# A decoder block on one Trainium2 core: 24 row maxima of cross attention moved into causal attention, the rest spread in pairs

## The chip, the cores and the metric

The kernel runs on one core of a Trainium2 chip. The time is the device time of one execution in microseconds (us); the median of several runs counts. TensorE (PE) multiplies, with its weight loads shown as PEld; VectorE (DVE), ScalarE (ACT) and GpSimd (POOL) do the rest, and SyncE (SP) issues DMAs. Each engine takes its instructions in order and waits on semaphores.

## The reference

One decoder layer on 2048 tokens of 256 channels: x = x + causal attention(layernorm(x)); x = x + cross attention(layernorm(x), context of 1601 tokens); x = x + a quantised feed-forward part with a depthwise convolution. What matters here is the cross attention with 16 heads of 16 channels:

```python
q, k, v = heads(x_q @ Wq.T + bq), heads(x_k @ Wk.T + bk), heads(x_v @ Wv.T + bv)
scores = einsum('bhqw,bhkw->bhqk', q, k) / sqrt(W) - 10000.0 * (1.0 - m)
p = softmax(scores, axis=-1)
h = einsum('bhqk,bhkw->bhqw', p, v)
```

## The kernel before, in words

**Cross attention** (`cross_attention`, from line 1234) works in 16 rounds: four blocks of 512 queries times four groups of four heads. A round has 13 steps, one for each tile of 128 keys. In a step TensorE makes four scores (keys x 512 queries, `score`, L1515), ScalarE takes their exponentials (L1384), and TensorE multiplies the step before by the values, in two halves of eight matmuls (`values`, L1526). The largest score of each query row has to be known before its round begins: it goes into the features of the queries as two more rows. These maxima are computed ahead. A round has NMAX = 52 of them: 48 matmuls of 128 queries by 512 keys (L1491) and four units that hold the last 65 keys for four query tiles (L1495). VectorE reduces each from PSUM (L1412, L1414). `units_of` (L1021) says which units go into a step: four in each, one behind each of the four scores, those of round r + 1 up to step 8 and those of round r + 2 from step 9 on, where TensorE also waits once for `feats_read`. The score of an even head takes rows 0 to 51 of the array and the unit beside it rows 64 to 113, or the other way round, since the units alternate between the halves. The units, the transposes of the query features (step 6, `feats`, L1465, copied by ScalarE at L1344), of the row maxima (step 10, `rows`) and of the round's output (step 2, `outs`) share a ring of four banks of PSUM (`Ring`, L1042). At step 8 VectorE finishes the maxima of the next round (L1421), and GpSimd prepares them. GpSimd also splits the queries into fp16 parts at the head of each round for the features two rounds ahead (L1316).

**Causal attention** (`attend`, L320) runs before, over 16 tiles of 128 queries. Its 43 score groups hold up to four key tiles each; a tile's first group is called opening here. Tiles 11 to 15 open at groups 23, 27, 31, 35 and 39, tile 10 at group 20. In a group TensorE transposes the probabilities (L956), and multiplies the group before by the values in two halves (L970); in an opening group it also makes the next tile's scores (L945 to L948), and VectorE then takes their row maximum (L785) and the residual of the tile before (L792). The values that follow an opening group wait for that residual.

The work of cross attention that is done early (normalising, queries, features, maxima of round 0) is written into this order by hand, in `Plan.write` (L265): `mid` is done between a group's two halves of values, `end` behind the second. Every engine goes through the same lists. All 52 maxima of round 0 are placed from group 14 on, two in each place up to group 19, then one in each, at mid and end, in an opening group only at end; the last stands in group 38. The first LEAD = 16 maxima of round 1 stand behind the last group. For its PSUM the plan deals out banks in turn (L241 to L257): from group 20 on this is the one bank 4 (`aux_ps`), from group 39 on five banks. A user of a bank waits until the reader of the last use is through (`bank` L814, `freed` L419). The features of round 0 are copied twice: into `q_feats`, and, half by half, into `q_wide` (L527), a cleared tile in which the other half of the rows is zero, so that a maximum multiplies all 128 rows.

Of the kernel before, what the change touches and what calls it, by code (L numbers as in the profile page):

```python
# [197 lines left out]
LEAD = 16  # L198
# [31 lines left out]
class Plan:  # L230

    def __init__(self):
        self.mid = {g: [] for g in range(-2, NG + 1)}
# [5 lines left out]
        for g in range(-2, NG + 1):  # L240
# [10 lines left out]
            for kind, n in self.mid[g] + self.end[g]:  # L251
# [13 lines left out]
    def write(self):  # L265
# [26 lines left out]
        add(first_group(13) + 3, "feats1")  # L292
        units = [("max", (0, j)) for j in range(NMAX)]
        for g in range(14, NG):
            opening = g == first_group(GROUP[g][0])
            for where in ((self.end,) if opening else (self.mid, self.end)):
                for n in range(2 if g < first_group(10) else 1):
                    if units:
                        where[g].append(units.pop(0))
                        if not units:  # L300
# [19 lines left out]
def attend(nc, cross, area, x_sb, ident, ident_b, ident_h, ones_f, stats, meanvar, std, rstd, preload, sem, v_steps, p_steps,  # L320
           x, ctx_in, mask, wa, wx, bx, cw, cb, cos, sin, cw_sb, cb_sb):
    with ExitStack() as st:
# [30 lines left out]
        q_wide = over(normed_at, "q_wide", [P, HG, BANK], FP16)  # L353
# [120 lines left out]
        def _(act):  # L474
            def tasks(todo):
                for kind, n in todo:
# [43 lines left out]
                    elif kind == "feats":  # L520
                        act.wait_ge(cross.feats_full, n + 1)
                        both = aux("feats", n).bitcast(FP16).rearrange("p (a n) -> p a n", a=HG // 2)
                        if n == 0:
                            act.wait_ge(wide_clear, 1)
                            for half in range(2):
                                rows = slice(half * HALF_ROWS, half * HALF_ROWS + C_ROW)
                                nc.scalar.activation(q_wide[:].rearrange("p (a b) n -> p b a n", b=2)[rows, half], both[rows], ACT.Copy).then_inc(wide_ready, 1)  # L527
# [38 lines left out]
        def _(pool):  # L566
# [23 lines left out]
            def tasks(todo):  # L590
                for kind, n in todo:
# [19 lines left out]
                    elif kind == "qz":  # L611
                        pool.wait_ge(turn_full, CH * QB)
                        nc.gpsimd.memset(q_wide[:], 0.0).then_inc(wide_clear, 1)
# [13 lines left out]
            for g in range(-1, NG + 1):  # L627
                tasks(PLAN.mid[g])
                tasks(PLAN.end[g])

        @block.vector
        def _(dve):
# [168 lines left out]
            for g, (i, tiles) in enumerate(GROUP):  # L801
                if g == first_group(i):
                    if i + 1 < TILES:
                        row_max(i + 1)
                    if i:
                        residual(i - 1)
                tasks(PLAN.mid[g])
# [5 lines left out]
        def _(pe):  # L813
# [7 lines left out]
            def tasks(todo):  # L821
                for kind, n in todo:
# [86 lines left out]
                    elif kind == "max":  # L909
                        r, j = n  # L910
                        h, t, c = FLAT[j]
                        if j == 0:
                            pe.wait_ge(cross.feats_read, r + 1)
                            pe.wait_ge(kf_copied, KT)
                            pe.wait_ge(wide_ready, 2)
                        half = slice(h % 2 * HALF_ROWS, h % 2 * HALF_ROWS + C_ROW)
                        to, pair = bank("max", n), (r % GROUPS * HG + h) // 2
                        queries, keys = (q_feats[r][half, h // 2, :], key_feats[half, pair, :]) if r else (q_wide[:, h, :], key_feats[:, pair, :])
# [62 lines left out]
            for g, (i, tiles) in enumerate(GROUP):  # L981
# [4 lines left out]
                transposes(g)  # L986
                if g:
# [30 lines left out]
FIRST = [sum(len(slot) for slot in UNITS[:k]) for k in range(STEPS + 1)]  # L1018

def units_of(r, k):  # L1021

    ahead, slot = (2, k - FINISH_STEP - 1) if k > FINISH_STEP else (1, k + STEPS - 1 - FINISH_STEP)
    if r + ahead >= ROUNDS:
        return 0, []
    return r + ahead, list(range(FIRST[slot], FIRST[slot + 1]))

def event_of(r, k):
# [5 lines left out]
    if k == FEATS_STEP and r + 2 < ROUNDS:  # L1035
        return "feats", r + 2
# [5 lines left out]
class Ring:  # L1042

    def __init__(self):
        self.place, self.reads = {}, []
        count = {"max": NMAX + LEAD, "feats": 2, "rows": 1, "out": 0, "wsum": 0}
# [6 lines left out]
        for r in range(ROUNDS):  # L1054
            for k in range(STEPS):
                target, js = units_of(r, k)
                for j in js:
# [176 lines left out]
def cross_attention(nc, cross, area, x_sb, quantiser, preload, stats, ident, ident_h, ones_f, sem, v_steps, w1, w2, w1q, w2q, wmean, wmean_inv, cw_sb, cw_scaled, cw_ready):  # L1234
    with ExitStack() as st:
# [48 lines left out]
        def _(pool):  # L1284
# [29 lines left out]
            for r in range(ROUNDS):  # L1314
                if r + 2 < ROUNDS:
                    splits.split(pool, (r + 2) // GROUPS * QT, (r + 2) % GROUPS, r + 2)  # L1316
# [23 lines left out]
        def _(act):  # L1340
# [36 lines left out]
            for r in range(ROUNDS):  # L1377
                for k in range(STEPS):
# [13 lines left out]
                    if k == FEATS_STEP and r + 2 < ROUNDS:  # L1392
                        feats(r + 2)
# [9 lines left out]
        def _(dve):  # L1403
            def maxes(js, r):
                for j in js:
# [24 lines left out]
            for r in range(ROUNDS):  # L1430
                for k in range(STEPS):
                    target, js = units_of(r, k)
                    maxes(js, target)
# [23 lines left out]
        def _(pe):  # L1457
# [26 lines left out]
            def maxes(js, r):  # L1484

                for j in js:
                    h, t, c = FLAT[j]
# [436 lines left out]
```

## Time and profile before

| | |
|---|---|
| median of 3 runs | 932.23 us (930.95 to 932.41) |
| the profiled execution | 930.88 us, its span 928.9 us |
| TensorE busy | 838.8 us, 90% |
| VectorE busy | 727.9 us, 78% |
| ScalarE busy | 639.8 us, 69% |
| GpSimd busy | 194.3 us, 21% |
| causal attention, groups 20 to 42 | about 185 to 292 us of the span |
| cross attention, 16 rounds | about 310 to 818 us of the span |

A line of the timeline gives start, duration, engine, line, operation, what it writes and reads, and in brackets the idle time of the engine before it and what ended that. Matmuls are pipelined, so one that is shown with 0.39 us can be followed by the next after 0.22. A line of a waits view gives total, times and longest.

### The profile page before, as it was taken

How to read it: one execution, taken by the hardware profiler on the slowest of the kernel's cores; microseconds unless marked ns; L12 is line 12 of the kernel's file. 1: busy time of each engine (PE TensorE's matmuls, PEld its weight loads, DVE VectorE, ACT ScalarE, POOL GpSimd, SP SyncE). 2: the span in 40 equal slices, each digit the busy share in tenths (PEclk: the TensorE clock that was granted, in tenths of full speed). 3: DMA queues.
4: the chain of work that ended last, by engine and by line, in shares of the span. 5: the costliest groups of instructions: out<-in, count | busy, mean ns of one | idle time of the engine just before them, and what ended most of it. 6: DMA issues, size and time to landing. Idle time of an engine off the chain costs nothing. (4 is left out here: it accounts for less than half of the span.)

```text
span 928.9 us, 17988 instructions
## 1 busy us (share of the span) xinstructions
PE 838.8 (90%) x7086; PEld 373.3 (40%) x7086; DVE 727.9 (78%) x1386; ACT 639.8 (69%) x1153; POOL 194.3 (21%) x264
## 2 busy tenths in 40 slices
PE   8989889999798799999999999999999998957666
PEld 5556656555455323222232222222232222325444
DVE  4746754645344789999999999999999997559976
ACT  1223534213222789999999999999999999855783
POOL 2321333000000001033123313331001001611661
PEclk9999999999998889999999999999999998988997
DMA  9000000000000200000000000000000000000002
GB/s 292 24 23 0 2 1 1 1 1 1 0 1 1 91 2 1 2 2 2 2 1 3 2 1 2 2 2 1 2 2 2 2 2 1 2 0 1 1 13 79
DMA packets 8993, 13.29 MB, mean 14 GB/s; under 512 B 1037, under 2 KB 7118, under 8 KB 8654
## 3 DMA queue, kind: packets, MB, share of 16 engines
q1 hardware_dynamic: 8910, 12.15, 3.9%
q8 instruction: 56, 0.92, 0.4%
q14 instruction: 27, 0.22, 0.1%
HBM read 9.92 MB, written 2.10 MB: 13 GB/s over the span
## 5 line engine op out<-in xcount | busy, mean ns | idle before, releaser
L1384 ACT ACTIVATE xprobs<-xs_ps 128x512 f32<-128x512 f32 x819 | 435.9, 597 | 28.1 <-PE xs_ps L1515 14.4
L1412 DVE TENSOR_REDUCE part_max<-m_ps 128x1 f32<-128x512 f32 x704 | 426.6, 678 | 13.6 <-PE m_ps L1491 11.7
L1526 PE MATMUL xo_ps<-xprobs,values_sb 128*32 128x256 f32 (+1 forms) x3328 | 268.8, 394 | 12.2 <-ACT outT L1360 6.9
L1515 PE MATMUL xs_ps<-q_feats,key_feats 52*128 52x512 f16 x819 | 246.4, 386 | 5.6 <-ACT xprobs L1384 4.1
L1491 PE MATMUL m_ps<-key_feats,q_feats 50*128 50x512 f16 x704 | 216.0, 384 | 0.0
L1526 PEld LDWEIGHTS xo_ps<-xprobs,values_sb 128*32 128x32 f32 (+1 forms) x3328 | 67.5, 108 | 150.3 <-ACT xprobs L1384 124.4
L1515 PEld LDWEIGHTS xs_ps<-q_feats,key_feats 52*128 52x128 f16 x819 | 54.2, 94 | 178.1 <-ACT xprobs L1384 142.8
L549 ACT ACTIVATE probsT<-tp 128x512 f32<-128x512 f32 (+3 forms) x43 | 23.4, 544 | 134.0 <-PE tp L956 134.0
L970 PE MATMUL o_ps<-v_sb,probsT 128*128 128x256 f32 x302 | 78.5, 386 | 3.5 <-DVE x_sb L792 3.4
L970 PEld LDWEIGHTS o_ps<-v_sb,probsT 128*128 128x128 f32 x302 | 52.9, 190 | 15.2 <-issue 7.0
L1191 POOL TENSOR_TENSOR normal<-out_sb,xtotal_inv 128x256 f32<-128x256 f32 x16 | 9.9, 619 | 213.3 <-DVE xtotal_inv L1201 213.3
L785 DVE TENSOR_REDUCE neg_row<-s_ps 128x1 f32<-128x129 f32 (+15 forms) x16 | 20.6, 1289 | 43.1 <-PE s_ps L948 43.1
L1656 PE MATMUL h_ps<-xT,w1q 128*128 128x512 f16 (+2 forms) x192 | 36.0, 332 | 19.4 <-DVE conv L1795 16.8
L1491 PEld LDWEIGHTS m_ps<-key_feats,q_feats 50*128 50x128 f16 x704 | 46.2, 93 | 3.5 <-DVE part_max L1412 3.2
L774 DVE TENSOR_REDUCE part_max<-aux_ps 128x1 f32<-128x512 f32 x42 | 28.9, 687 | 17.8 <-PE aux_ps L920 17.7
L1785 POOL TENSOR_TENSOR act_out<-act_out,quant_bc 128x768 f32<-128x768 f32 (+1 forms) x19 | 32.7, 1761 | 43.2 <-ACT quant_bc L1749 43.2
L945 PE MATMUL s_ps<-kT,qT 128*128 128x512 f32 (+4 forms) x86 | 37.0, 511 | 2.8 <-ACT probs L541 2.0
L1288 POOL TENSOR_SCALAR shift<-xneg_max 128x16 f32<-128x16 f32 x15 | 3.0, 203 | 171.6 <-DVE xneg_max L1421 171.6
L948 PE MATMUL s_ps<-kT,qT 128*128 128x512 f32 (+4 forms) x86 | 37.7, 519 | 0.0
L1656 PEld LDWEIGHTS h_ps<-xT,w1q 128*128 128x128 bf16 x192 | 17.5, 103 | 37.5 <-issue 26.8
L1736 ACT ACTIVATE conv<-h_ps,cb_sb,cw_scaled 128x768 f32<-128x768 f32 (+1 forms) x24 | 22.0, 915 | 13.4 <-PE h_ps L1656 13.3
L619 POOL TENSOR_SCALAR shift<-xneg_max 128x16 f32<-128x16 f32 x1 | 0.2, 202 | 125.8 <-DVE xneg_max L780 125.8
(259 smaller groups left out, 1058.4 us busy)
## 6 DMA issues: line engine op xcount, KB each, us to landing
out_dram<-x_sb SPq DMA_DIRECT2D x8, 256.0 KB, 2.1
x_sb<-x_dram SPq DMA_DIRECT2D x3, 512.0 KB, 9.8
cos_sb<-cos_dram SPq DMA_DIRECT2D x4, 256.0 KB, 5.3
sin_sb<-sin_dram SPq DMA_DIRECT2D x4, 256.0 KB, 5.4
ctx_sb<-ctx_in_dram SPq DMA_DIRECT2D x1, 1024.0 KB
q_feats<-max_rows SPq DMA_DIRECT2D x64, 2.0 KB
w1f<-w_dram SPq DMA_DIRECT2D x1, 1024.0 KB, 5.6
w2f<-w_dram SPq DMA_DIRECT2D x1, 1024.0 KB, 7.6
```

Source lines behind the costliest of these rows:

```text
L549: nc.scalar.activation(probsT[:, g % 4, 0:n], tp[g % 2][:, 0:n], ACT.Copy).then_inc(tp_copied, 1)
L774: nc.vector.tensor_reduce(part_max[r][:, t, h, c:c + 1], aux("max", n), AX.X, ALU.max).then_inc(cross.max_read, 1)
L945: nc.tensor.matmul(s_ps[:, cols], q[:, 0, :], kT[:, 0, cols], start=True, stop=False)
L948: last = nc.tensor.matmul(s_ps[:, cols], q[:, 1, :], kT[:, 1, cols], start=False, stop=True)
L970: last = nc.tensor.matmul(o_ps[:, 0:D], probsT[0:k, g % 4, n * P:(n + 1) * P], v_sb[0:k, j, :], start=j == 0, stop=g == THROUGH[i] - 1 and ...
L1384: nc.scalar.activation(probs[n % 2][0:keys, h, :], score_bank(r, k, h)[0:keys, :], ACT.Exp, scale=1.0 / GAIN).then_inc(exps_done, 1)
L1412: nc.vector.tensor_reduce(parts[:, t, h, c:c + 1], bank[:], AX.X, ALU.max).then_inc(max_read, 1)
L1491: last = nc.tensor.matmul(bank[:], q_feats[r % GROUPS][half, h // 2, t * P:(t + 1) * P], key_feats[half, pair, c * BANK:(c + 1) * BANK], s ...
L1515: nc.tensor.matmul(score_bank(r, k, h)[0:keys, :], key_feats[half, (r % GROUPS * HG + h) // 2, k * P:k * P + keys], q_feats[r % GROUPS][ha ...
L1526: last = nc.tensor.matmul(o_ps[h * 32:(h + 1) * 32, cols], values_sb[0:keys, k, g * HG + h, :], probs[n % 2][0:keys, h, cols], start=k == ...
L1656: last = nc.tensor.matmul(h_ps[i % 2][:, lo:hi], w1q[:, c, f * P:(f + 1) * P], xT[part][:, c, a + lo:a + hi], start=c == 0 and part == 0, ...
L1785: nc.gpsimd.tensor_tensor(act_out[:, f, a:e], act_out[:, f, a:e], quant_bc[b % 2][:, 0:e - a], ALU.mult).then_inc(scaled, 1)
```

## The change

- `Plan` gets a third place in a group, `front`, behind the transposes and ahead of the first half of the values. From group 20 on a group that isn't opening has a maximum at front, mid and end. The list of maxima grows by the first IN_ROWS = 24 of round 1; it now reaches group 42.
- The lead behind the last group stays at 16 units, now units 24 to 39 of round 1. LEAD counts 40.
- The features of round 1 are made at group 25 instead of 34, and those of round 2, before in cross attention, at group 38. Round 1 gets a `q_wide` of its own, so two more copies and a clearing (`qz1`, group 23). The splits for round 2 (`qs2`) go to group 27.
- In cross attention the features are made three rounds ahead (SHIFT). The 740 maxima that are left are dealt out in pairs over 191 steps: two pairs in most steps and one in 12 of them, behind the first two scores. The wait for `feats_read` stands at the first unit of a round.

```diff
-LEAD = 16
+IN_ROWS = 24
+LEAD = IN_ROWS + 16
...
-        add(first_group(13) + 3, "feats1")
-        units = [("max", (0, j)) for j in range(NMAX)]
+        add(first_group(11), "qz1")
+        add(first_group(11) + 2, "feats1")
+        add(first_group(12), "qs2")
+        add(first_group(14) + 3, "feats2")
+        units = [("max", (0, j)) for j in range(NMAX)] + [("max", (1, j)) for j in range(IN_ROWS)]
         for g in range(14, NG):
             opening = g == first_group(GROUP[g][0])
-            for where in ((self.end,) if opening else (self.mid, self.end)):
-                for n in range(2 if g < first_group(10) else 1):
+            early = g < first_group(10)
+            for where in ((self.end,) if opening else (self.mid, self.end) if early else (self.front, self.mid, self.end)):
+                for n in range(2 if early else 1):
...
-        lead = [("max", (1, j)) for j in range(LEAD)]
+        lead = [("max", (1, j)) for j in range(IN_ROWS, LEAD)]
...
-                        if n == 0:
-                            act.wait_ge(wide_clear, 1)
+                        if n < 2:
+                            act.wait_ge(wide_clear, n + 1)
                             for half in range(2):
...
-                        queries, keys = (q_feats[r][half, h // 2, :], key_feats[half, pair, :]) if r else (q_wide[:, h, :], key_feats[:, pair, :])
+                        queries, keys = q_wide[r][:, h, :], key_feats[:, pair, :]
...
                 transposes(g)
+                tasks(PLAN.front[g])
                 if g:
                     values(g - 1, 0)
...
-FIRST = [sum(len(slot) for slot in UNITS[:k]) for k in range(STEPS + 1)]
+PAIRS_LEFT = ((ROUNDS - 1) * NMAX - LEAD) // 2
+MAX_STEPS = (ROUNDS - 2) * STEPS + FINISH_STEP + 1
+SHIFT = 3
...
-    ahead, slot = (2, k - FINISH_STEP - 1) if k > FINISH_STEP else (1, k + STEPS - 1 - FINISH_STEP)
-    if r + ahead >= ROUNDS:
-        return 0, []
-    return r + ahead, list(range(FIRST[slot], FIRST[slot + 1]))
+    step = r * STEPS + k
+    if step >= MAX_STEPS:
+        return []
+    first, last = (NMAX + LEAD + 2 * (PAIRS_LEFT * n // MAX_STEPS) for n in (step, step + 1))
+    return [divmod(n, NMAX) for n in range(first, last)]
...
-    if k == FEATS_STEP and r + 2 < ROUNDS:
-        return "feats", r + 2
+    if k == FEATS_STEP and r + SHIFT < ROUNDS:
+        return "feats", r + SHIFT
...
-                    target, js = units_of(r, k)
-                    if js and k == FINISH_STEP + 1:
-                        pe.wait_ge(feats_read, target + 1)
+                    units = units_of(r, k)
                     for h in range(HG):
                         score(r, k, h)
-                        maxes(js[h:h + 1], target)
+                        maxes(units[h:h + 1])
```

## Rows read from the trace of the kernel before

**Rows 1.** Stages: us, busy us (instructions) of PE, PEld, DVE, ACT, POOL, clock, DMA share, GB/s.
```profile
185.30:292.40 107.10, 97.84 (x430) 62.03 (x430) 42.84 (x79) 28.74 (x41) 0.62 (x3) 1.00 0.00 1
...
347.80:753.50 405.70, 395.75 (x4426) 120.29 (x4422) 397.99 (x705) 388.86 (x730) 84.89 (x125) 1.00 0.01 2
```

**Rows 2.** Timeline of ScalarE in cross attention: start, us, line, operation; copies of a round's output.
```profile
441.78 0.60 ACT L1360 ACTIVATE outT<-xo_ps 128x512 f32<-128x512 f32 x1
...
472.95 0.61 ACT L1360 ACTIVATE outT<-xo_ps 128x512 f32<-128x512 f32 x1
```

**Rows 3.** Timeline of TensorE in round 4: two half steps' first score.
```profile
448.04 0.39 PE L1515 MATMUL xs_ps<-q_feats,key_feats 52*128 52x512 f16 x1
...
449.15 0.39 PE L1515 MATMUL xs_ps<-q_feats,key_feats 52*128 52x512 f16 x1
```

**Rows 4.** Waits of TensorE, its weight loads and VectorE, 344 to 760 us: total, times, longest.
```profile
PE m_ps L1471 <- DVE part_max L1412: 2.2, 11, 0.2
...
PEld m_ps L1491 <- DVE part_max L1412: 2.6, 12, 0.2
...
DVE part_max L1412 <- PE m_ps L1491: 5.7, 14, 0.4
```

**Rows 5.** Timeline of VectorE in cross attention: 24 maxima in a row.
```profile
430.64 14.43 DVE L1412 TENSOR_REDUCE part_max<-m_ps 128x1 f32<-128x512 f32 x24
```

**Rows 6.** Timeline of TensorE in causal attention, groups 28 to 30: one bank for the maxima.
```profile
226.68 0.39 PE L920 MATMUL aux_ps<-key_feats,q_wide 128*128 128x512 f16 x1 [0.21 <-DVE part_max L774]
...
227.85 0.39 PE L920 MATMUL aux_ps<-key_feats,q_wide 128*128 128x512 f16 x1
228.08 0.60 PE L956 MATMUL tp<-ident,probs 128*128 128x128 f32 x4
...
229.38 0.38 PE L920 MATMUL aux_ps<-key_feats,q_wide 128*128 128x512 f16 x1
...
230.55 0.39 PE L920 MATMUL aux_ps<-key_feats,q_wide 128*128 128x512 f16 x1
230.77 0.38 PE L956 MATMUL tp<-ident,probs 128*128 128x128 f32 x2
```

**Rows 7.** Timeline of TensorE at the features of round 1 and the maximum behind them.
```profile
260.62 0.61 PE L904 MATMUL aux_ps<-ident_h,q_tok 128*128 128x128 f16 x8
...
262.34 0.39 PE L920 MATMUL aux_ps<-key_feats,q_wide 128*128 128x512 f16 x1 [1.12 <-ACT q_feats L528]
```

**Rows 8.** Groups of instructions of ScalarE, 151 to 155 us: the copies into q_wide.
```profile
L527 ACT ACTIVATE q_wide<-aux_ps 50x1024 f16<-50x1024 f16 x2 | 2.0, 1018 | 2.0 <-PE aux_ps L904 2.0
```

**Rows 9.** Timeline of the last round, which has no maxima: TensorE and ScalarE.
```profile
796.01 0.39 PE L1515 MATMUL xs_ps<-q_feats,key_feats 52*128 52x512 f16 x2
...
796.90 0.39 PE L1515 MATMUL m_ps<-q_feats,key_feats 52*128 52x512 f16 x1
...
797.40 0.61 ACT L1384 ACTIVATE xprobs<-m_ps 128x512 f32<-128x512 f32 x1
...
799.54 0.61 ACT L1384 ACTIVATE xprobs<-m_ps 128x512 f32<-128x512 f32 x1
```

**Rows 10.** Timeline of TensorE in round 4 around the features' transposes.
```profile
454.70 0.39 PE L1515 MATMUL xs_ps<-q_feats,key_feats 52*128 52x512 f16 x1
...
455.50 0.61 PE L1471 MATMUL m_ps<-ident_h,q_tok 128*128 128x128 f16 x8 [0.20 <-DVE part_max L1412]
...
456.83 0.39 PE L1515 MATMUL xs_ps<-q_feats,key_feats 52*128 52x512 f16 x1
```

**Rows 11.** Busy time and granted clock in three stretches; columns as in rows 1.
```profile
322.20:325.60 3.40, 0.04 (x4) 0.01 (x2) 1.51 (x3) 3.37 (x6) 0.00 (x0) 0.75 0.00 0
323.90:330.70 6.80, 5.11 (x32) 1.39 (x33) 2.88 (x5) 5.12 (x10) 0.00 (x0) 0.50 0.00 0
...
842.80:907.50 64.70, 44.68 (x340) 31.12 (x338) 58.20 (x84) 50.55 (x67) 28.57 (x16) 1.00 0.03 10
```

**Rows 12.** Waits of TensorE, 842.8 to 907.5 us: total, times, longest.
```profile
PE t_ps L1676 <- DVE spread L1813: 6.0, 2, 3.0
```

More of the change, by code:

```diff
@@ L233, in __init__ @@
     def __init__(self):
+        self.front = {g: [] for g in range(-2, NG + 1)}
         self.mid = {g: [] for g in range(-2, NG + 1)}
@@ L250, in __init__ @@
                     self.given[i + 1] = last.get(bank)
-            for kind, n in self.mid[g] + self.end[g]:
+            for kind, n in self.front[g] + self.mid[g] + self.end[g]:
                 for part in range({"qk": 2}.get(kind, kind in PSUM_KINDS)):
@@ L352, in attend @@
         key_tok = [over(cross.q_feats_at, f"key_tok{i}", [P, H, HALF_ROWS], FP16, skip=i * H * HALF_ROWS * 2) for i in range(NFK)]
-        q_wide = over(normed_at, "q_wide", [P, HG, BANK], FP16)
+        q_wide = [over(normed_at, f"q_wide{r}", [P, HG, BANK], FP16, skip=r * HG * BANK * 2) for r in range(2)]
         causal = area.place("causal", [P, P + 1], BF16)
@@ L522, in tasks @@
                         both = aux("feats", n).bitcast(FP16).rearrange("p (a n) -> p a n", a=HG // 2)
-                        if n == 0:
-                            act.wait_ge(wide_clear, 1)
+                        if n < 2:
+                            act.wait_ge(wide_clear, n + 1)
                             for half in range(2):
                                 rows = slice(half * HALF_ROWS, half * HALF_ROWS + C_ROW)
-                                nc.scalar.activation(q_wide[:].rearrange("p (a b) n -> p b a n", b=2)[rows, half], both[rows], ACT.Copy).then_inc(wide_ready, 1)
+                                nc.scalar.activation(q_wide[n][:].rearrange("p (a b) n -> p b a n", b=2)[rows, half], both[rows], ACT.Copy).then_inc(wide_ready, 1)
                         nc.scalar.activation(q_feats[n][:], both, ACT.Copy).then_inc(cross.feats_read, 1)
@@ L611, in tasks @@
                     elif kind == "qz":
-                        pool.wait_ge(turn_full, CH * QB)
-                        nc.gpsimd.memset(q_wide[:], 0.0).then_inc(wide_clear, 1)
+                        if n:
+                            pool.wait_ge(v_full, 2 * QB)
+                            pool.wait_ge(qk_full, 2 * QB)
+                        else:
+                            pool.wait_ge(turn_full, CH * QB)
+                        nc.gpsimd.memset(q_wide[n][:], 0.0).then_inc(wide_clear, 1)
                     elif kind == "qs":
@@ L627, in _ @@
             for g in range(-1, NG + 1):
+                tasks(PLAN.front[g])
                 tasks(PLAN.mid[g])
@@ L806, in _ @@
                         residual(i - 1)
+                tasks(PLAN.front[g])
                 tasks(PLAN.mid[g])
@@ L986, in _ @@
                 transposes(g)
+                tasks(PLAN.front[g])
                 if g:
@@ L1046, in __init__ @@
         self.place, self.reads = {}, []
-        count = {"max": NMAX + LEAD, "feats": 2, "rows": 1, "out": 0, "wsum": 0}
+        count = {"max": NMAX + LEAD, "feats": SHIFT, "rows": 1, "out": 0, "wsum": 0}
         def use(kind, r, j=0):
@@ L1055, in __init__ @@
             for k in range(STEPS):
-                target, js = units_of(r, k)
-                for j in js:
+                for target, j in units_of(r, k):
                     use("max", target, j)
@@ L1403, in _, with maxes @@
         def _(dve):
-            def maxes(js, r):
-                for j in js:
+            def maxes(units):
+                for r, j in units:
                     h, t, c = FLAT[j]
@@ L1482, in rows, with maxes @@
                 last.then_inc(rows_full, 1)
-            def maxes(js, r):
-                for j in js:
+            def maxes(units):
+                for r, j in units:
                     h, t, c = FLAT[j]
+                    if j == 0:
+                        pe.wait_ge(feats_read, r + 1)
                     half = slice(h % 2 * HALF_ROWS, h % 2 * HALF_ROWS + C_ROW)
@@ L1563, in _ @@
                         weight_sums()
-                    if k == FEATS_STEP and r + 2 < ROUNDS:
-                        feats(r + 2)
+                    if k == FEATS_STEP and r + SHIFT < ROUNDS:
+                        feats(r + SHIFT)
                     if k == MAX_STEP and r + 1 < ROUNDS:
```

20 lines of the change are left out of this document (9 added, 11 removed).

## The prediction

> **What bounds the kernel now.** I read the page first: by the shares of the whole span no engine but GpSimd can be left out, so I cut the span into stages. The change touches two. In the one from 185.3 to 292.4 us (causal attention from score group 20 to the end) TensorE is busy in 97.84 of 107.10 us and VectorE in 42.84: this stage is TensorE's, and VectorE has room. From 347.8 to 753.5 us (thirteen rounds of cross attention) TensorE has 395.75, VectorE 397.99, ScalarE 388.86 of 405.70 us: all three are nearly full [rows 1]. The question is which of the three sets the pace there, since the change takes work from VectorE above all.
>
> The copies of a round's output on ScalarE stand 31.17 us apart [rows 2], so a round is 31.17 us. Inside a round the half steps (two scores, two maxima, half of the values) begin on TensorE at 448.04 and 449.15, 1.11 us apart, with no wait in front of them, and go on like that [rows 3]. 26 half steps are 28.9 us; the other 2.3 us are the turns of TensorE that are no half step (output, features, row maxima). So a round is TensorE's own stream almost to the end. What it waits for VectorE is small: in 344 to 760 us it is 2.2 us ahead of the features' transposes and 2.6 us ahead of maxima, 4.8 us together, while VectorE waits 5.7 us for TensorE [rows 4]. VectorE is just as near its limit: 24 maxima in 14.43 us, 0.60 us each [rows 5], is 2.4 us for a step of four, against TensorE's 2.22. Both engines lean on each other; neither has much to give.
>
> **The change part by part.** *What the added maxima cost.* From group 20 to group 38 the plan gives the maxima one bank of PSUM, aux_ps, and the diff leaves that as it is. The turn of one bank is the price: a maximum's matmul begins at 229.38 and the next at 230.55, 1.17 us later, and a maximum that has to wait stands at 226.68 with the next at 227.85, again 1.17 [rows 6]: the matmul, VectorE's read of the bank, and the way there and back. A group with two maxima takes from 228.08 to 230.77, 2.69 us [rows 6], in which the second turn of the bank is hidden by the next group's transposes and values. With a third maximum at the front (behind the group's transposes, and nothing else stands between it and the end maximum of the group before) three turns make 3.51 us: 0.82 us more. What stands behind the waiting front matmul on TensorE is both halves of the values, so nothing is done meanwhile. In the group behind an opening one it is worse: its values wait for the residual anyway, VectorE comes to the opening's maximum only behind that, and the bank comes free at 226.68 [rows 6]; the front takes that place, mid and end follow a whole turn later: 1.17 us. Groups 21 to 38 hold 14 fronts, 5 of them behind an opening: 5 x 1.17 + 9 x 0.82 = 13.2 us.
>
> The other 10 of the 24: group 38's end slot was empty and is filled, and nine go to groups 39 to 42, where five banks take turns and only the matmul's own place counts, 227.85 to 228.08, 0.23 us [rows 6]: 9 x 0.23 = 2.1 us. Features of round 2 come into causal attention, ahead of group 38's end maximum, on the one bank: from 260.62 to the next maximum at 262.34 such a turn takes 1.72 us, 1.12 of them TensorE's wait for ScalarE's copy [rows 7]; with the 0.23 of the maximum, 1.9 us. Features of round 1 move from group 34 to 25 at the same price, but now with two copies into q_wide ahead of theirs, 1018 ns each [rows 8], and the bank is held for them: 2.04 us more, with TensorE standing. Sum on causal attention: 13.2 + 2.1 + 1.9 + 2.0 = 19.2 us. Bounds: with all 24 at a bare 0.23 us and no stall, 5.5 us; with all 24 at 1.17 and both features' terms, 32 us. I take 19.2, since every maximum of [rows 6] that lacks 1.17 us of cover shows the turn.
>
> Nothing else there costs. The clearing of the second q_wide and the splits for round 2 are put into GpSimd's queue, which works 0.62 us of these 107 [rows 1]; without that cover a clearing could hold the features. VectorE's reads lie in its idle time. SP's queue is passed by nothing: no DMA is added or moved.
>
> *What cross attention gains.* 24 maxima are 14.4 us of VectorE [rows 5], 1.0 us a round, and they can bring TensorE back the waits of [rows 4]: between 0 and 4.8 us; I take 3.6, nearer the top, since a relief of 1.0 us a round is above the 0.37 us that is waited for. The 370 pairs that are left fall on 191 steps, so 12 steps have two maxima instead of four. In the last round, which has none, a half step takes TensorE 796.01 to 796.90, 0.89 us, so the second half would give 0.22; but there ScalarE's chain of exponentials sets 797.40 to 799.54, 2.14 us a step [rows 9], and 2.22 - 2.14 leaves 0.08. 12 x 0.08 = 1.0 us; bounds 0 and 12 x 0.22 = 2.6. Features three rounds ahead make thirteen features' turns instead of fourteen: the half step with one runs from 454.70 to 456.83 [rows 10], 2.13 us, 1.02 over a plain one, 0.20 of it a wait that is counted already: 0.8 us. The wait for feats_read moves from step 9 to a round's first maximum, and costs nothing: the features are copied at least ten steps before. Sum: 3.6 + 1.0 + 0.8 = 5.4 us; bounds 0.8 and 8.2.
>
> Net: 19.2 - 5.4 = 13.8 us. The profiled execution took 930.88 us, 1.35 under the median of 932.23; 930.9 + 13.8 = 944.7, and as the median stood above that execution I put the new one at 945.
>
> **The rivals.** *Cross attention is VectorE's.* Its 397.99 of 405.70 us [rows 1] speak for it: then each maximum taken away is worth its full 0.60 us, 14.4 us, with the 0.8 of the features 15.2. Against it: in the rows TensorE runs half steps back to back and VectorE is the one that waits (5.7 us against 4.8) [rows 4]. It would give 930.9 + 19.2 - 15.2 = 935.
>
> *The clock falls.* The pause of TensorE behind the features of round 1 is 1.12 + 2.04 = 3.2 us [rows 7, 8]. A pause like that stands in this trace: from 322.2 to 325.6 TensorE does 0.04 us of work, and from 323.9 to 330.7 the granted clock is 0.50, the 1.2 GHz level [rows 11]. 6.8 us at half speed do 3.4 us of work; the time would be 948. Against it: two waits of up to 3.0 us stand in the feed-forward part, and the clock stays at 1.00 through 842.8 to 907.5 [rows 11, 12]. The Trainium skill (TensorE: Matmul & The Clock Gate, Part 1: The HAM clock gate) has the array return to half its clock after idleness; by that rule this is the rival, and the rows bear it out once and deny it twice.
>
> *Faster.* The bank's turns are covered: the front matmuls fall into time in which TensorE waits anyway (the whole group would have to have slack, which the rows don't show), causal attention pays 24 x 0.23 + 1.9 + 2.0, 9.4 us, and cross attention gives the 15.2 of the first rival: 925. The point that decides is whether the stage from 185.3 to 292.4 grows by less than cross attention gives. Against it stand the 1.17 us of [rows 6].
>
> *It doesn't do what it says*: the 24 go in, but pairs that bunch in some steps leave VectorE as late as before; cross attention gives 0.8 us and the time is 949.
>
> **How the numbers follow.** The forecast (944.7, its own range 941 to 950) has 0.55; VectorE's pace 0.17; the clock 0.14; the last rival 0.05; faster 0.07; 0.02 is left for no change. A measurement of this kernel tells about 0.2% from no change. Faster by more 0.07, within 0.02, slower 0.91. The range reaches down to the first rival and up over the clock's: 934 to 952.
>
> **What would show it.** Right: the distance between a front maximum's matmul and the mid's is 1.17 us in groups 21 to 38, waits of TensorE for part_max in that stage rise to over 8 us, cross attention begins some 19 us later; rounds stand 30.7 to 30.9 us apart, with waits of TensorE for VectorE below 2 us in all. Wrong: rounds of 30.1 us would make cross attention VectorE's; a stage that grows by less than 10 us would refute the price of the bank; a granted clock of 0.50 near group 25 would be the second rival.

## The result, and the profile after

The changed kernel takes 959.53 us (958.47 to 960.21) against 932.18 in the same comparison: ratio 1.0297 [1.0285, 1.031], 27.35 us slower. The forecast was slower by 13.8, the range ended at 952.

Where the 28.96 us lie that the profiled span is longer (957.86 against 928.90) comes from four marks in both traces: ScalarE's copy of group 20's transposed probabilities (191.67 before, 193.52 after), the first score of cross attention (309.95, 337.91), the output copy of round 0 (347.84, 378.82) and that of round 13 (753.46, 782.03). So: +1.85 ahead of group 20, where a stretch at half the granted clock (67.1 to 70.5 us) lies ahead of all that the change touches (of the runs below some show none there, one, or two, with that copy anywhere from 191.66 to 195.21); +26.1 in causal attention with the lead, +3.0 in round 0, -2.4 in rounds 1 to 13, +0.4 behind them.

The stages, columns as in [rows 1]; the first and third line answer to it (the first stage is now 27 us longer), the second is round 0:

```profile
187.10:321.40 134.30, 112.60 (x461) 71.51 (x462) 59.12 (x103) 31.79 (x44) 1.99 (x6) 0.92 0.00 1
337.90:378.80 40.90, 36.87 (x346) 9.92 (x346) 31.59 (x54) 34.70 (x62) 3.41 (x13) 0.83 0.14 53
378.80:782.10 403.30, 392.80 (x4390) 118.47 (x4386) 386.76 (x683) 387.29 (x729) 83.52 (x122) 1.00 0.01 2
```

The granted clock of causal attention, 1.00 in [rows 1], is 0.92. Five stretches make that, cut out here with the same columns (0.50 is the 1.2 GHz level); there was none in this stage before:

```profile
213.90:217.30 3.40, 3.40 (x10) 2.38 (x9) 1.39 (x2) 0.61 (x2) 0.00 (x0) 0.50 0.00 0
224.10:231.00 6.90, 5.61 (x14) 3.69 (x15) 2.07 (x3) 0.93 (x2) 0.00 (x0) 0.51 0.00 0
241.20:244.60 3.40, 3.09 (x8) 2.32 (x9) 1.25 (x3) 1.48 (x3) 0.00 (x0) 0.50 0.02 5
268.50:271.90 3.40, 3.40 (x9) 2.67 (x9) 0.69 (x1) 0.57 (x2) 0.00 (x0) 0.50 0.00 0
295.80:299.20 3.40, 3.40 (x9) 2.59 (x9) 1.38 (x2) 0.59 (x2) 0.00 (x0) 0.50 0.00 0
```

What TensorE waits for in this stage (193 to 321 us, waits view) answers the question of the bank:

```profile
PE aux_ps L933 <- DVE part_max L787: 13.4, 12, 2.5
PE aux_ps L933 <- ACT q_feats L535: 4.3, 2, 3.2
```

A group behind an opening, on TensorE's timeline, answers to [rows 6]: the front waits 1.65 us, and front, mid and end stand 1.18 us apart, the forecast turn. Four values fit between two of them; it is the front's own wait that nothing covers.

```profile
197.37 0.39 PE L933 MATMUL aux_ps<-key_feats,q_wide 128*128 128x512 f16 x1 [1.65 <-DVE part_max L787]
197.60 1.03 PE L983 MATMUL o_ps<-v_sb,probsT 128*128 128x256 f32 x4
198.55 0.39 PE L933 MATMUL aux_ps<-key_feats,q_wide 128*128 128x512 f16 x1
198.78 1.03 PE L983 MATMUL o_ps<-v_sb,probsT 128*128 128x256 f32 x4
199.73 0.39 PE L933 MATMUL aux_ps<-key_feats,q_wide 128*128 128x512 f16 x1
```

The fronts behind the other four openings wait too, on the same timeline. A stretch at 0.50 begins near the end of each wait (213.9, 241.2, 268.5, 295.8):

```profile
213.54 0.39 PE L933 MATMUL aux_ps<-key_feats,q_wide 128*128 128x512 f16 x1 [1.29 <-DVE part_max L787]
...
241.51 0.61 PE L933 MATMUL aux_ps<-key_feats,q_wide 128*128 128x512 f16 x1 [2.48 <-DVE part_max L787]
...
267.36 0.39 PE L933 MATMUL aux_ps<-key_feats,q_wide 128*128 128x512 f16 x1 [2.18 <-DVE part_max L787]
...
295.69 0.54 PE L933 MATMUL aux_ps<-key_feats,q_wide 128*128 128x512 f16 x1 [1.89 <-DVE part_max L787]
```

The features of round 1, at group 25, answer to [rows 7, 8]: two copies into `q_wide`, then that into `q_feats`, and TensorE stands 3.20 us. The stretch at 224.1 begins in that pause.

```profile
221.01 0.61 PE L918 MATMUL aux_ps<-ident_h,q_tok 128*128 128x128 f16 x8
221.65 2.06 ACT L534 ACTIVATE q_wide<-aux_ps 50x1024 f16<-50x1024 f16 x2 [2.80 <-PE aux_ps L918]
...
223.73 1.02 ACT L535 ACTIVATE q_feats<-aux_ps 128x1024 f16<-128x1024 f16 x1
...
224.81 0.61 PE L933 MATMUL aux_ps<-key_feats,q_wide 128*128 128x512 f16 x1 [3.20 <-ACT q_feats L535]
```

In cross attention the output copies of rounds 2 and 3 stand 30.92 us apart, where [rows 2] had 31.17; over rounds 1 to 13 a round takes 30.1 to 31.4 us:

```profile
440.87 0.60 ACT L1376 ACTIVATE outT<-xo_ps 128x512 f32<-128x512 f32 x1
...
471.79 0.61 ACT L1376 ACTIVATE outT<-xo_ps 128x512 f32<-128x512 f32 x1
```

Its waits (378.8 to 782.1 us) answer to [rows 4]. VectorE now waits 14.8 us for TensorE instead of 5.7, so it has slack; TensorE's wait at the features (L1486, 2.2 before) is 0.5, but one at the row maxima's transposes (L1496) has come:

```profile
DVE part_max L1428 <- PE m_ps L1508: 14.8, 35, 1.2
...
PEld m_ps L1508 <- DVE part_max L1428: 1.7, 7, 0.2
PE m_ps L1496 <- DVE part_max L1428: 1.2, 5, 0.3
...
PE m_ps L1486 <- DVE part_max L1428: 0.5, 2, 0.3
```

### The profile page after: what moved, and what is told of

Read it like the earlier page. It is cut to its first block and busy times, and to the rows that moved or that the text cites. A ratio compares the mean times of both kernels' runs of the same rounds, so it can differ in the third digit from the quotient of the medians.

```text
span 957.9 us, 17994 instructions
## 1 busy us (share of the span) xinstructions
PE 853.1 (89%) x7086; PEld 380.4 (40%) x7086; DVE 731.5 (76%) x1386; ACT 641.5 (67%) x1155; POOL 196.0 (20%) x265
## 5 line engine op out<-in xcount | busy, mean ns | idle before, releaser
L1428 DVE TENSOR_REDUCE part_max<-m_ps 128x1 f32<-128x512 f32 x682 | 416.3, 681 | 26.2 <-PE m_ps L1508 24.8
L1508 PE MATMUL m_ps<-key_feats,q_feats 50*128 50x512 f16 x682 | 209.7, 386 | 0.0
L983 PE MATMUL o_ps<-v_sb,probsT 128*128 128x256 f32 x302 | 85.3, 411 | 0.4 <-DVE x_sb L805 0.4
L787 DVE TENSOR_REDUCE part_max<-aux_ps 128x1 f32<-128x512 f32 x58 | 40.0, 689 | 34.1 <-PE aux_ps L933 33.9
L983 PEld LDWEIGHTS o_ps<-v_sb,probsT 128*128 128x128 f32 x302 | 58.3, 205 | 13.2 <-issue 6.2
L798 DVE TENSOR_REDUCE neg_row<-s_ps 128x1 f32<-128x129 f32 (+15 forms) x16 | 20.6, 1289 | 43.4 <-PE s_ps L961 43.4
L1508 PEld LDWEIGHTS m_ps<-key_feats,q_feats 50*128 50x128 f16 x682 | 43.4, 94 | 2.5 <-DVE part_max L1428 2.1
L933 PE MATMUL aux_ps<-key_feats,q_wide 128*128 128x512 f16 x58 | 25.2, 434 | 20.8 <-DVE part_max L787 13.8
L1751 ACT ACTIVATE conv<-h_ps,cb_sb,cw_scaled 128x768 f32<-128x768 f32 (+1 forms) x24 | 21.9, 915 | 13.7 <-PE h_ps L1671 13.6
```

The lines of the kernel that those rows point to most:

```text
L787: nc.vector.tensor_reduce(part_max[r][:, t, h, c:c + 1], aux("max", n), AX.X, ALU.max).then_inc(cross.max_read, 1)
L983: last = nc.tensor.matmul(o_ps[:, 0:D], probsT[0:k, g % 4, n * P:(n + 1) * P], v_sb[0:k, j, :], start=j == 0, stop=g == THROUGH[i] - 1 and ...
L1428: nc.vector.tensor_reduce(parts[:, t, h, c:c + 1], bank[:], AX.X, ALU.max).then_inc(max_read, 1)
L1508: last = nc.tensor.matmul(bank[:], q_feats[r % GROUPS][half, h // 2, t * P:(t + 1) * P], key_feats[half, pair, c * BANK:(c + 1) * BANK], s ...
L1751: nc.scalar.activation(conv[i % NCONV][:, 0:e - a], h_ps[i % 2][:, 1:1 + e - a], ACT.Identity, bias=cb_sb[:, f:f + 1], scale=cw_scaled[:, ...
```

## The experiments

Three questions: is it the clock, and which pauses lower it; what do the places cost without it; and what limits the rounds. A group's length below is the distance between ScalarE's copies of two successive groups' transposed probabilities, in us:

| group | before | changed | fill | short | latefront |
|---|---|---|---|---|---|
| 24 | 3.09 | 5.97 | 4.47 | 3.88 | 3.10 |
| 25 | 2.37 | 7.42 | 7.09 | 6.43 | 6.26 |
| 26 | 8.82 | 12.01 | 9.98 | 11.08 | 10.41 |
| 28 | 4.48 | 6.98 | 5.66 | 6.75 | 4.48 |
| 29 | 2.47 | 3.31 | 3.31 | 2.72 | 2.47 |
| 30 | 12.87 | 14.04 | 14.04 | 13.03 | 12.86 |
| 32 | 10.24 | 12.75 | 11.35 | 12.29 | 10.23 |
| 36 | 3.89 | 6.56 | 5.06 | 6.15 | 3.88 |
| 37 | 2.63 | 3.53 | 3.53 | 2.94 | 2.63 |
| 20 to cross attention | 118.28 | 144.39 | 136.50 | 137.21 | 123.82 |

**The pauses filled.** Matmuls that nobody reads, in TensorE's waits at the fronts and behind the features of round 1:

```diff
+            def fill(g, n):
+                for _ in range(n):
+                    nc.tensor.matmul(tp[(g + 1) % 2][:], ident_h[:], key_feats[:, 0, 0:BANK], start=True, stop=True)
...
+                if PLAN.front[g] and g < first_group(15):
+                    pe.wait_ge(tp_copied, g)
+                    fill(g, 5 if g == first_group(i) + 1 else 2)
                 tasks(PLAN.front[g])
...
+                if ("feats", 1) in PLAN.end[g]:
+                    tasks(PLAN.end[g][:1])
+                    fill(g, 12)
+                    tasks(PLAN.end[g][1:])
```

> Same kernel as after, with matmuls that nobody reads in TensorE's waits of groups 21 to 38 (five of 0.22 us ahead of a front maximum behind an opening group, two ahead of the other fronts, twelve behind the features of round 1). Theory (the bank's turns cost some 19 us, and the pauses bring low-clock stretches that cost 8 us more): the stretches at 0.50 in groups 24 to 36 go, the groups behind an opening fall to 1.2 us over before, and the time is 951 us (949 to 953). Rival (the clock falls for another reason, or the added matmuls lengthen the turns): stretches stay, 959 us or more.

949.39 us (948.20 to 953.45), 10.1 less than the changed kernel. The profiled execution is the one of 953.45; two stretches at 0.50 ahead of group 20 hold it up, which the table leaves out. Causal attention by windows:

```profile
195.10:311.80 116.70, 106.16 (x479) 63.79 (x478) 56.62 (x99) 29.91 (x42) 1.99 (x6) 1.00 0.00 1
```

The clock is 1.00 up to 311.8 us. In the table the groups without a stretch (29, 30, 37) keep their length to 0.01 us, and those with one (24, 25, 26, 28, 32, 36) lose 0.3 to 2.0: 8.1 us in all, which a 0.2 in group 33 takes to 7.9. More work in the same places made the kernel faster; that shows the clock as cause. What is left, 136.50 - 118.28 = 18.2 us, is the price of the places, but for the maxima behind the last group: there both kernels run in part at 0.50, 6.8 us of it here and 10.2 before. The last experiment takes that out.

**One kind of pause filled.** The fronts' alone, and that behind the features alone (the two halves of the edit above; the second with a wait on `tp_copied` ahead of its matmuls):

> The changed kernel with unread matmuls only in TensorE's waits at the fronts of groups 21 to 38; the 3.2 us pause behind the features of round 1 stays. Theory (every low stretch of the granted clock follows the pauses near it): the four stretches near the fronts go, the 6.8 us one behind the features' pause stays; about 952 us, 2.5 more than with all pauses filled (949.4). Rival A (the features' pause starts the whole series): nothing goes, 959. Rival B (only the fronts' pauses matter): 949.

> The changed kernel with twelve unread matmuls only in the pause behind the features of round 1. Theory: only the 6.8 us stretch near 224 us goes, 957 us. Rival A (that pause starts the series): all stretches go, 949. Rival B (only the fronts matter): no change, 959.

950.11 and 955.15 us, where theory said 952 and 957 and the rivals 949 or 959. The first can't be told by its time from the 949.39 with both filled, so the traces have to decide. Windows of 210 to 232 us and of 232 to 300, first with the fronts filled, then with the features' pause filled:

```profile
210.00:232.00 22.00, 18.57 (x73) 10.69 (x73) 8.01 (x13) 6.16 (x8) 1.37 (x3) 0.92 0.00 1
232.00:300.00 68.00, 59.12 (x263) 35.15 (x261) 33.38 (x58) 17.35 (x24) 0.62 (x3) 1.00 0.00 0
```

```profile
210.00:232.00 22.00, 19.22 (x85) 10.86 (x82) 8.21 (x14) 6.16 (x8) 1.38 (x3) 1.00 0.00 0
232.00:300.00 68.00, 54.89 (x217) 34.34 (x217) 32.33 (x58) 16.45 (x23) 0.62 (x3) 0.92 0.00 0
```

Each kind brings its own stretches: the features' pause that near group 25 (3.4 us of it are left with the fronts filled), the fronts' pauses the three behind it. One sign speaks for more than the nearest pause: with only the features' pause filled the stretch near 213.9, ahead of it, was gone as well.

**The bank's turn made shorter.** VectorE reads 128 of 512 columns:

```diff
-nc.vector.tensor_reduce(part_max[r][:, t, h, c:c + 1], aux("max", n), AX.X, ALU.max)
+wide = P if n < (1, IN_ROWS) else BANK
+nc.vector.tensor_reduce(part_max[r][:, t, h, c:c + 1], aux("max", n)[:, 0:wide], AX.X, ALU.max)
```

> The changed kernel, VectorE reads 128 of 512 columns of the maxima in causal attention (the maxima of these units leave 384 columns out). Theory (a turn of the one bank is matmul + VectorE's read of 0.69 us + the way between): the turn falls from 1.17 to 0.65 to 0.85 us, three turns then fit into the 2.69 us of a group of four tiles, the fronts of the nine middle groups cost nearly nothing and the five behind an opening 0.7 each: cross attention begins 8 to 12 us earlier, 944 to 950 us, with fewer low stretches as the pauses get shorter. Rival (the fronts cost TensorE's own work and the residual's place, not the bank): turn as short, but cross attention begins less than 4 us earlier, 955 or more.

946.05 us. Cross attention begins 7.1 us earlier, less than the 8 to 12 expected; 3.8 us more come from round 0, which has less time at 0.50 in this profile. The read takes 292 ns instead of 692, and of TensorE's waits:

```profile
PE aux_ps L934 <- DVE part_max L788: 8.6, 7, 2.1
PE aux_ps L934 <- ACT q_feats L535: 4.3, 2, 3.2
```

At full clock the fronts of groups 29, 30 and 37 now cost 0.25, 0.16 and 0.31 us instead of 0.84, 1.17 and 0.90: their own place and little more. So it is the turn that was paid. Another expectation failed too: waits stayed long enough for five stretches at 0.50, as many as in the changed kernel, 17 us instead of 20.5.

**Without the fronts.** Only ten of the 24, behind group 38 and in groups 39 to 42:

```diff
-IN_ROWS = 24
+IN_ROWS = 10
...
-... else (self.mid, self.end) if early else (self.front, self.mid, self.end)):
+... else (self.mid, self.end) if g < first_group(15) else (self.front, self.mid, self.end)):
```

> The changed kernel without its 14 fronts in groups 21 to 38: ten of the second round's maxima in causal attention instead of 24, behind group 38 and in groups 39 to 42. Theory (the fronts' turns of the one bank are 13.2 us and the low stretches near them some 5.5 us): 941 us, with the stretch behind the features of round 1 left. Rival (it is the features' moves and the copies, not the fronts): 950 or more.

941.39 us; 941 was expected, but not all of the way there: causal attention gave 20.6 us and not 18.7, and rounds 1 to 13 took 406.6, 3.4 more than in the changed kernel. The table gives the other terms: groups 24, 28 to 33, 36 and 37 are back at their old length, group 26 has 1.59 more, in which the stretch behind the features stands, group 25 has 3.89 more and group 34 (9.67 instead of 11.48) 1.81 less, so moving the features of round 1 is free and the two copies are 2.08 us; group 38, with a maximum and the features of round 2, has 2.03 more (4.40 instead of 2.37).

**Without a second `q_wide`.** Round 1's maxima take the 50 rows of `q_feats`:

```diff
-                        if n < 2:
+                        if n < 1:
                             act.wait_ge(wide_clear, n + 1)
...
-queries, keys = q_wide[r][:, h, :], key_feats[:, pair, :]
+queries, keys = (q_feats[r][half, h // 2, :], key_feats[half, pair, :]) if r else (q_wide[r][:, h, :], key_feats[:, pair, :])
```

> After, but the maxima of round 1 read the features themselves (50 rows), so the second q_wide, its clearing and its two copies are gone. Theory: TensorE's pause behind the features of round 1 falls from 3.2 to 1.1 us and the low-clock stretch near it goes: 2.0 + 2.5 us less, 955 us. Rival (that stretch comes from the front maxima, not from the pause): 957.5 us. Second rival (full rows kept the array busier): more stretches at 0.50 and over 960 us.

961.91 us (958.91 to 963.03), a miss. The pause at the features did fall to 1.12 us, but a maximum on 50 rows among matmuls on 128 takes more of TensorE's time. The next instruction begins 0.32 us behind it (299.49 to 299.81 here, 0.23 in the changed kernel, 303.07 to 303.30), and it stands 0.31 behind the last value:

```profile
299.18 0.38 PE L983 MATMUL o_ps<-v_sb,probsT 128*128 128x256 f32 x1
299.49 0.39 PE L933 MATMUL aux_ps<-key_feats,q_feats 50*128 50x512 f16 x1
299.81 0.66 PE L969 MATMUL tp<-ident,probs 128*128 128x128 f32 x4
```

By the Trainium skill (TensorEngine Tiling (Array Packing), Key Properties) a change of the tiling mode drains the array; the 0.32 against 0.23 fits that if 50 rows count as another mode, which no run here tests. So the copies buy back about what they cost. The time is that of the second rival, but the profiled execution, the fastest of the four, has fewer stretches at 0.50 in causal attention, 13.6 us instead of 20.5; one still stands behind the features (223.8). Whether the slower ones have more was not seen.

**Cross attention dealt as before, and the change without its 24.** First the four units a step of the kernel before, the rest as changed; then IN_ROWS = 0 with the features as late as before, but three rounds ahead, and the spread:

```diff
-    first, last = (NMAX + LEAD + 2 * (PAIRS_LEFT * n // MAX_STEPS) for n in (step, step + 1))
+    return [(r + ahead, j) for j in range(4 * slot, 4 * slot + 4) if (r + ahead, j) >= (1, LEAD)]
```

```diff
-IN_ROWS = 24
+IN_ROWS = 0
...
+        add(first_group(13) + 3, "feats1")
+        add(first_group(14), "qs2")
+        add(first_group(15) + 1, "feats2")
```

> After, but cross attention's 740 maxima are dealt out as before, four to a step, with none in the first six steps of round 0. Theory (a round is TensorE's stream, and VectorE's relief gives back only its few waits): rounds 1 to 12 go back to about 31.17 us, 0.1 us a round longer than after; 960 to 961 us. Rival (cross attention is VectorE's): rounds differ by 0.6 us or more and the time is 967 us.

> Before, with the features three rounds ahead alone: no maxima of round 1 in causal attention, features of round 1 at group 34 as before, those of round 2 at group 40, and four maxima to every step. Theory: one features' turn of 1.0 us leaves cross attention and 0.6 us comes into causal attention: 931.5 us (930 to 933), no difference. Rival (features three ahead cost by themselves, in GpSimd's or ScalarE's order): 935 us or more.

959.38 and 931.83 us: neither can be told from the kernel it is compared with (959.53; 931.35, ratio 0.9998 [0.9989, 1.0008]). Dealt as before, rounds 1 to 13 take 405.15 us against 403.21, so the spread is worth 1.9 us there, in the profile. The time doesn't show it: in that profile the stages around the rounds are 3.2 us shorter in all, with their stretches at 0.50 in other places. Shifted features are worth nothing: rounds 1 to 13 take 405.6 us with and without.

**VectorE relieved in cross attention.** It reads 128 of 512 columns, in the kernel before and in the changed one:

```diff
-nc.vector.tensor_reduce(parts[:, t, h, c:c + 1], bank[:], AX.X, ALU.max)
+nc.vector.tensor_reduce(parts[:, t, h, c:c + 1], bank[:, 0:P], AX.X, ALU.max)
```

> The kernel before, VectorE reads 128 of 512 columns of every maximum in cross attention (the maxima leave 384 columns out), which takes over 0.2 us from each of 676 reads. Theory (TensorE and ScalarE set the round; VectorE only makes TensorE wait 4.8 us in thirteen rounds): rounds fall from 31.17 to 30.8 us at most, rounds 1 to 13 from 405.6 to 401 or more, 927 us. Rival (VectorE sets the round): rounds of 30.0 us or less, 915 us.

> The changed kernel, VectorE reads 128 of 512 columns of every maximum in cross attention (384 left out). Theory A (the steps that keep four maxima still make TensorE wait for VectorE, 3.6 us in rounds 1 to 13, so the waits that I had counted as gained are still there): rounds 1 to 13 fall from 403.2 to 399.6 to 401 us. Rival (the spread has already taken VectorE off TensorE's way, and ScalarE or TensorE sets all of it): they stay within 0.5 us of 403.2.

In the kernel before: 929.70 us, ratio 0.9971 [0.9959, 0.9982], less of a gain than the 927 expected. Rounds 1 to 13 by windows:

```profile
350.30:752.80 402.50, 394.90 (x4426) 117.60 (x4422) 185.22 (x704) 387.39 (x729) 84.83 (x125) 1.00 0.01 2
```

VectorE is busy less than half the time and most rounds are 30.92 us, where 30.8 at most was expected: 3.0 us in thirteen is all that it held up. That ends the rival "Cross attention is VectorE's". In the changed kernel: 956.32 us, and rounds 1 to 13 fall from 403.2 to 401.5, by 1.7, just short of theory A's 2.2 to 3.6 but not the rival's nothing. The two matmul waits for VectorE (1.2 and 0.5 us, above) are 1.7 us, and they are gone.

**The pauses ahead of cross attention filled.** In the kernel before, TensorE also waits between the attentions and in round 0 [rows 11]:

```diff
+            for task in PLAN.end[NG]:
+                if task[0] == "max" and 5 <= task[1][1] <= 11:
+                    fill({5: 6, 11: 7}.get(task[1][1], 1))
+                tasks([task])
+            fill(4)
...
-                        maxes(js[h:h + 1], target)
+                        maxes(js[h:h + 1], target, 14 if (r, k, h) == (0, WSUM_STEP + 1, 2) else 1)
```

> The kernel before with unread matmuls in TensorE's waits between causal and cross attention (6, five times 1, 7 and 4) and the last maximum ahead of the 3.36 us pause in round 0 written fourteen times. Theory: the granted clock stays at 1.00 from 293 to 331 us, where the kernel before has 10.2 and 6.8 us at 0.50; matmuls at half speed there cost 1.7 us in the last q groups and 2.5 us in round 0: about 927 us. Rival (it is not the waits that lower the clock): both stretches stay, 931.

929.87 us, ratio 0.9979 [0.9965, 0.9993], the sign of the theory and a third of its size. Up to 324.4 us, where the kernel before has 0.83, the clock is 1.00; a stretch of 3.4 us at 324.4 stayed:

```profile
293.00:324.40 31.40, 29.32 (x205) 11.49 (x205) 27.38 (x53) 18.30 (x32) 1.51 (x7) 1.00 0.18 68
```

The same fills in the change without its 24, and with ten late ones:

> The change without any of its 24 maxima (features three rounds ahead, units spread) and with the unread matmuls that hold the granted clock between the two attentions and in round 0. Theory: as the kernel before with these matmuls alone, 929 to 930 us. Rival (spread and filled pauses help each other): 927 or less.

> The same with ten of the second round's maxima in groups 38 to 42 and features of round 1 and 2 as late as without them. Theory: ten places of 0.23 us and the two copies of 1.02 us cost 4 us, five steps with two maxima bring 1 us at most: 932 to 933 us, 2 to 4 more than without the ten. Rival (maxima on five banks lie in TensorE's waits): 928.

930.27 us (0.9974 [0.9965, 0.9983]) and 937.42. The first is as expected, and level with the fills alone. The ten cost 7 us, more than the 2 to 4 forecast: in the profiles 3.7 in causal attention, as the theory has it, but 1.1 more in rounds 1 to 13, of which the first twelve take 31.1 to 31.8 us with five steps relieved, and 1.6 ahead of group 20, where a stretch at 0.50 stands that the edit doesn't touch. Why rounds get longer with fewer maxima was not settled.

**All pauses filled in the changed kernel**, the edits of the first and the last experiment together:

> The changed kernel with unread matmuls in all the named pauses: at the fronts, behind the features of round 1, between the two attentions, and the maximum ahead of the 3.36 us pause in round 0 written fourteen times. Theory (apart from the granted clock the change costs what its places cost, 18 us, less 2.4 us in rounds 1 to 13): against the kernel before with its own pauses filled (929.9) 16 us more, 946. Rival (round 0 loses 3.0 us by the spread of the units and not by the clock): 949 as with the first set of fills alone.

945.07 us. Causal attention with the lead, and round 0, by windows:

```profile
195.20:330.70 135.50, 123.72 (x563) 74.03 (x562) 71.80 (x131) 34.68 (x49) 1.99 (x6) 1.00 0.00 1
330.80:366.40 35.60, 34.34 (x359) 10.47 (x359) 31.30 (x54) 34.45 (x62) 3.37 (x13) 1.00 0.16 61
```

The kernel before with its pauses filled, over the same stretch:

```profile
192.00:308.20 116.20, 106.00 (x470) 65.52 (x468) 56.05 (x107) 31.61 (x46) 0.62 (x3) 1.00 0.00 1
```

With both at full clock, group 20 to cross attention takes 135.56 us here and 116.28 there: the price of the places is 19.3 us. The 26.1 us are these and 6.8 of clock: 7.9 at the fronts and the features, less about 1.0 behind the last group, where the kernel before had lost more (20.90 us for group 42 and the lead, 19.82 in the changed kernel, 18.90 and 18.83 at full clock).

Round 0 takes 35.7 us instead of 40.9 (37.9 in the kernel before, at 0.91): the 3.0 us that it had lost are the clock's. With the same round 0 the kernels of these experiments take 37.2 us (short reads), 39.3 and 39.4 (one kind of pause filled) and 40.9 (the first fills; the changed kernel) with 3.4, 10.2, 10.2, 13.6 and 13.6 us of it at 0.50; the kernel before has 6.8. So the loss goes with the time at 0.50, but that time varies from profile to profile, and how much of it the change brings was not settled. Against the kernel before with its pauses filled but for one stretch, 945.07 - 929.87 = 15.2 us are left as the price of the change itself.

## Why the prediction was wrong

*What failed: the clock.* The sum has no term for it, and the second rival gives it one pause, that behind the features, once, 3.4 us, with a chance of 0.14. That stretch came, and groups 25 and 26, in which it lies, lost 2.4 us. But four more came with it, at the fronts behind the openings, and round 0 lost another 3.0 us. In causal attention the five cost 7.9 us, 6.8 with what the lead behind the last group lost less. The step that failed is that the fronts' turns were priced as time and not also looked at as pauses: 1.17 us more on a wait that is already there makes 1.3 to 2.5 us of standing TensorE, several times. "The rows bear it out once and deny it twice" was read from two waits of 3.0 us in the feed-forward part [rows 12], another stage with other work around them. By the Trainium skill (TensorE: Matmul & The Clock Gate, A second HAM failure mode: psum-queue depth-cycling) a kernel that cycles through banks of PSUM can idle briefly between its matmuls so often that the clock swings between its levels; this trace agrees in the short waits, 1.29 to 2.48 us beside the stretches at 0.50, though it is one bank here that is waited for.

The trace of the kernel before had shown it. Behind the last group of causal attention, waits for VectorE's read of a maximum stand ahead of and in a stretch of 10.2 us at 0.50:

```profile
294.60 0.39 PE L920 MATMUL aux_ps<-key_feats,q_feats 50*128 50x512 f16 x1 [1.37 <-DVE part_max L774]
...
299.68 0.60 PE L920 MATMUL s_ps<-key_feats,q_feats 50*128 50x512 f16 x1 [1.49 <-DVE part_max L774]
```

```profile
296.60:306.80 10.20, 8.46 (x25) 4.95 (x25) 8.46 (x17) 2.68 (x4) 0.00 (x0) 0.50 0.01 2
...
907.60:917.80 10.20, 7.82 (x36) 5.75 (x37) 9.35 (x18) 5.71 (x10) 4.09 (x3) 0.50 0.05 16
```

And the window of the two waits, 842.8 to 907.5 us, ends just where the next stretch at 0.50 begins, in a wait of 2.22 us that ends at 908.55; another (835.9 to 842.7) ends where it starts. The feed-forward part has waits with a stretch and waits without.

*The sum of the miss.* The profiled span grew by 28.96 us and not by 13.8. Of the 15.2 us between them the clock has 6.8 in causal attention and the lead and 3.0 in round 0, cross attention's smaller gain 3.0, the stretch ahead of group 20 1.85 (no work of the change; luck of the execution), the places 0.1 and what lies behind round 13 0.4.

*What held: the price of the places.* 19.2 us were forecast for causal attention, 19.3 were measured with both kernels at full clock. The two copies were forecast at 2.0 and took 2.08, the features of round 2 with group 38's maximum 1.9 and 2.03, the nine maxima from group 39 on 2.1 and 1.0. For the fronts 19.3 - 2.08 - 2.03 - 1.0 = 14.2 are left against 13.2. So the total is nearer than its terms: the fronts were a microsecond too low and the nine as much too high, and that the two cancel is luck. The sentence that nothing is done in a turn was wrong (values are), but the wait at the front is the same.

*What was too large: the gain of cross attention.* 5.4 us were forecast, rounds 1 to 13 gave 2.4. Of VectorE's waits 3.0 us could be had at all (the kernel before with short reads), not 4.8: of the weight loads' 2.6 us only a part was TensorE's time. 1.7 of them stayed, with waits at the row maxima (1.2) and the features (0.5); that the steps which keep four maxima still press VectorE would explain them and wasn't tested by itself. 1.3 came against the 3.6 forecast. Between the two kernels with short reads there are 1.1 us (402.6 to 401.5) for the twelve relieved steps and the missing features, forecast together at 1.8; the features made three rounds ahead had brought nothing alone. And round 0, without the clock's part, gained nothing that could be told.

*The rivals.* "Faster" fell with the 13.4 us of waits; "doesn't do what it says" has the truth of the spread, which is worth 1.9 us in the rounds and nothing in the time that could be told. Of the signs named ahead, the 1.17 us, the waits above 8 us (13.4) and the clock at 0.50 near group 25 came; cross attention began 28 us later and not 19, rounds were longer than 30.9 and TensorE's waits for VectorE in them 3.4 us, not below 2.

## What to carry to other kernels

Before taking work from a busy engine, shorten that work until it is absent and see what the stage gives: here 3.0 of 405.6 us, though VectorE was 98% busy.

## What the runs showed of the hardware

In causal attention of the changed kernel a stretch at 0.50 began inside waits of TensorE of 2.48 and 3.20 us and within 1.2 us behind waits of 1.29, 1.89 and 2.18 us, and unread matmuls in these waits took the stretches away. Not each pause has one: the 1.65 us ahead of 197.37 had none beside it in the changed kernel, though in the kernel without a second `q_wide` a stretch begins at 196.4, by the same wait of 1.65 us; the same pause can go either way from one execution to the next. Which pauses do it is left open beyond that. The five stretches, 20.5 us at 0.50, cost 7.9 us, less than half of their length; the one of 3.4 us ahead of group 20, where TensorE is busy throughout, came with 1.85 us, more than half.
